# A two-block transformer kernel on one core: earlier set-up, moved half-precision splits in attention, chunk order, and where expert weights are applied

## The chip, the cores and the metric

The kernel runs on one NeuronCore of one Trainium2 chip, in one launch. The metric is the device time of one execution in microseconds (us). Five engines run their own instruction streams and meet at semaphores: PE (TensorE), DVE (VectorE), ACT (ScalarE), POOL (GpSimd) and SP (SyncE, which here only issues DMAs).

## The reference

Eight sequences of 512 tokens, 128 features each, all float32. Two blocks follow one another, each of this form:

```python
xn = layernorm(x)
s = attention(xn)
g = silu(moe(xn))
x = x + s * g
```

Block 0: `attention` is softmax attention with 16 heads of 8 features, with biases and an output projection; `moe` takes the two best of 8 experts per token (F = 352, `gelu(x w1) * (x v1)`, then `w2`) and weights their outputs by the softmax of the router. Block 1: `attention` is causal linear attention without a softmax (a running sum of the outer products k v^T along the sequence, multiplied by q, then by a small matrix per head, then by Wc); its `moe` takes two of 8 experts (F = 512, `gelu(x Wi + bi) * sigmoid(x Wg + bg)`, then `Wo`, a residual and a layer norm inside the expert), with the two weights scaled to sum 1. Only the token's own two experts contribute.

## The kernel before

It is written as five hand-ordered programs, one for each engine, and the order within each is that of the text. The tokens' activations (`xres`, `attn`) stay on chip. Products that need full precision are three matmuls with a high and a low half of each operand (`split3`, L321 to L323). The stages, in time order:

- **Set-up and first norm.** SP loads `x` in two halves, then weights; POOL and DVE clear the tile `zeros`, from which the routing table `slots_x` and unused rows of `q_halves` are filled by DMA. `norm(0)` makes, sequence by sequence, statistics (DVE), a root (POOL, L755), the normalised rows (ACT, L1393), their transposes (PE, L955), the high and low halves of these (ACT, DVE) and the router's products (PE). `setup()` on DVE splits the projection weights once `ld_a` is complete.
- **Attention.** `steps()` runs a step u = -3 to 32; step u (0 to 31) treats the group of four heads g = u mod 4 of sequence b = u div 4. A step has 16 score matmuls (L1002) for u, whose exponentials ACT takes (L1277), 16 score matmuls (L1008) for u+2, whose row maxima DVE takes (L1602), and the products with v (L1103) of what ACT has finished. Steps 1 to 24 are a loop with eight bodies; the rest are written out. In the step with g = 2, PE also projects keys and queries of sequence b+2 (`project`, bank 6); ACT reads that bank in `high_half` (L1267) at its score tile (t, j) = (2, 2) and (3, 2), DVE in `low_half` (L1591) at (2, 3) and (3, 3). `keep_busy` (L1092) is a full-width matmul whose result nobody reads; it is issued in the steps that are written out. The first routing (`choices(0)` on DVE ahead of step -3, then `totals`, `positions` in step -2) sends tokens to slots: POOL scatters rows of `xn` into `slots_x` (L788) during attention, and prepares expert weights between.
- **Experts of block 0**, 23 tiles of 512 slots, 3 chunks of F each, outputs scattered back to token order (L829).
- **combine(0) and norm(1).** Per sequence: add the two rows (DVE), silu (ACT, L1411), product with `attn` (POOL, L761), add to `xres` (DVE, L1797), then norm as above.
- **Routing of block 1 and chunks.** 32 chunks of 128 tokens. `chunk(m)` on PE has the output product of chunk m-3 (L1181), the projection of chunk m+3 (L1191 to L1193), the running sum over the outer products of chunk m (L1203) and some 128-wide products. Odd chunks' outer products are made by DVE, even ones by POOL (L379), between 64 scatters (L788) into `slots_x[1]`.
- **Experts of block 1**, 23 tiles, 4 chunks of F each: ACT takes gelu and a tanh (L1332, L1335), DVE multiplies (L1721) and ends the tile before in four parts, one per chunk (`residual`, `variance`, `center`, `normalize`, L1705); POOL adds a bias to the next tile (L804) and scatters (L829).
- **combine(1)**. Per sequence: ACT scales the first row (`first_rows`, L1383), DVE adds the second times its weight (L1789), silu (L1411), product (POOL, L761), add (L1797), store.

## Time and profile before

| | us |
|---|---|
| three runs | 1140.35, 1156.39, 1164.7 (median 1156.39) |
| the profiled execution | 1153.37, of which the span 1151.4 |
| PE, DVE, ACT, POOL busy | 86%, 74%, 53%, 51% of the span |

The profile is of one execution. Lines such as L1002 are lines of the kernel before. Idle time stands in brackets with what ended it. PEclk is TensorE's granted clock as a share of full speed: 1.00 is 2.4 GHz, 0.50 is 1.2 GHz. A window's busy time on PE is the time covered by matmuls, however slow the clock makes them.

### The profile page before, as it was taken

What the parts mean: (1) busy time and instruction counts of PE and PEld (TensorE: products, weight loads), DVE (VectorE), ACT (ScalarE), POOL (GpSimd) and SP (SyncE); (2) the same over time, 40 slices, a digit from 0 to 9 for tenths busy, and PEclk for the clock granted to TensorE, in tenths of its full rate; (3) what the DMA queues carried; (4) which work ended last, traced back from release to release, by engine and by line L of the source; (5) the groups of instructions that cost most, each with busy time, mean ns of one, the idle gap of its engine ahead of it and who ended that gap; (6) DMA issues with size and microseconds to landing.
All of it is one profiled execution on the core that took longest, in us unless ns stands there. A gap on an engine that the chain in (4) does not pass through costs nothing.

```text
span 1151.4 us, 21081 instructions
## 1 busy us (share of the span) xinstructions
PE 986.5 (86%) x5622; PEld 635.3 (55%) x5624; DVE 847.4 (74%) x1872; ACT 609.4 (53%) x1186; POOL 585.2 (51%) x631
## 2 busy tenths in 40 slices
PE   4588999999999999989999935888887999999920
PEld 3432343443434344378888835655556888888820
DVE  7576699999979898245445538688883999999946
ACT  4225588787868777732223216223334666566524
POOL 6257243433533440025555545388782677767754
PEclk9656699999989999999999965699998999999975
DMA  9874334344442541236666542022243677776635
GB/s 287 290 219 145 118 99 139 116 148 153 139 154 100 163 135 53 83 107 193 189 189 178 179 115 77 27 64 67 69 150 95 195 214 200 209 212 192 185 91 160
DMA packets 121871, 169.75 MB, mean 147 GB/s; under 512 B 18561, under 2 KB 82402, under 8 KB 118626
## 3 DMA queue, kind: packets, MB, share of 16 engines
q1 hardware_dynamic: 96706, 110.94, 33.4%
q0 software_dynamic: 16672, 54.08, 13.5%
q10 hardware_dynamic: 8448, 4.20, 1.4%
q8 instruction: 19, 0.31, 0.1%
q14 instruction: 26, 0.21, 0.1%
HBM read 106.71 MB, written 63.76 MB: 148 GB/s over the span
## 4 chain that ended last, share of the span: by engine, by line
PE 64%; issue 9%; DVE 9%; DMA 6%; SPq 4%; ACT 4%; POOL 1%; another core or an unknown queue 1%; DVEq 0%; ACTq 0%; POOLq 0%
PE ps L1002 11%; PE ps L1103 11%; PE ps L1148 8%; PE ps L321 5%; PE ps L323 5%; PE ps L322 5%; PE ps L1008 3%; PE ps L1203 3%; DMA stage<-in_L_ffn_bo 3%; PE ps L1046 2%; ACT stage L1277 2%; DVE stage L1705 1%; PE ps L1121 1%; PE ps L1092 1%
## 5 line engine op out<-in xcount | busy, mean ns | idle before, releaser
L1602 DVE TENSOR_REDUCE nmax<-ps 128x1 f32<-128x512 f32 x512 | 323.4, 682 | 41.1 <-PE ps L1008 39.1
L1277 ACT ACTIVATE stage<-ps 128x512 f32<-128x512 f32 x512 | 274.2, 594 | 72.2 <-PE ps L1002 62.2
L829 POOL DMA_INDIRECT token_y<-stage,ids_now x184 | 192.8, 1048 | 139.4 <-DVE stage L1657 59.1
L1008 PE MATMUL ps<-stage,stage 32*128 32x512 f32 x512 | 193.2, 533 | 16.5 <-DMA stage<-q_halves 9.4
L1002 PE MATMUL ps<-stage,stage 32*128 32x512 f32 x512 | 177.1, 507 | 16.9 <-ACT stage L1277 13.7
L1148 PE MATMUL ps<-stage,stage 128*128 128x128 f32 (+1 forms) x1288 | 172.3, 277 | 5.5 <-DVE stage L1717 4.3
L1148 PEld LDWEIGHTS ps<-stage,stage 128*128 128x128 f32 (+1 forms) x1288 | 164.1, 191 | 22.0 <-issue 5.5
L1002 PEld LDWEIGHTS ps<-stage,stage 32*128 32x128 f32 x512 | 72.0, 192 | 175.3 <-ACT stage L1277 142.6
L788 POOL DMA_INDIRECT slots_x<-xn,pos x128 | 132.8, 1037 | 53.7 <-issue 36.8
L1103 PE MATMUL ps<-stage,stage 128*32 128x512 f32 x1024 | 146.6, 646 | 0.0
L321 PE MATMUL ps<-stage,stage 128*128 128x512 f32 x322 | 140.8, 437 | 3.6 <-issue 3.6
L323 PE MATMUL ps<-stage,stage 128*128 128x512 f32 x322 | 127.5, 396 | 0.0
L322 PE MATMUL ps<-stage,stage 128*128 128x512 f32 x322 | 126.8, 394 | 0.0
L1332 ACT ACTIVATE stage<-ps,ebcol 128x512 f32<-128x512 f32 x92 | 63.3, 689 | 83.3 <-PE ps L323 63.1
L1330 ACT ACTIVATE stage<-ps 128x512 f32<-128x512 f32 (+1 forms) x69 | 41.2, 597 | 120.0 <-PE ps L323 50.6
L1008 PEld LDWEIGHTS ps<-stage,stage 32*128 32x128 f32 x512 | 77.5, 198 | 33.6 <-DVE nmax L1602 18.7
L1717 DVE TENSOR_TENSOR stage<-ps,stage 128x512 f32<-128x512 f32 (+1 forms) x69 | 47.3, 686 | 61.9 <-PE ps L323 31.9
L1721 DVE SCALAR_TENSOR_TENSOR stage<-stage,stage 128x512 f32<-128x512 f32 x92 | 63.1, 685 | 25.4 <-ACT stage L1335 16.5
L323 PEld LDWEIGHTS ps<-stage,stage 128*128 128x128 f32 x322 | 59.6, 185 | 15.4
L321 PEld LDWEIGHTS ps<-stage,stage 128*128 128x128 f32 x322 | 60.4, 188 | 11.9 <-issue 2.3
L322 PEld LDWEIGHTS ps<-stage,stage 128*128 128x128 f32 x322 | 60.4, 187 | 7.9
L1335 ACT ACTIVATE stage<-ps,ebcol 128x512 f32<-128x512 f32 x92 | 63.2, 687 | 1.6 <-PE ps L323 0.6
(222 smaller groups left out, 1533.2 us busy)
## 6 DMA issues: line engine op xcount, KB each, us to landing
stage<-halves_w SPq DMA_DIRECT2D x23, 1024.0 KB
stage<-halves_w SPq DMA_DIRECT2D x23, 704.0 KB
stage<-slots_x SPq DMA_DIRECT2D x46, 260.0 KB
stage<-q_halves SPq DMA_DIRECT2D x32, 256.0 KB
halves_w<-stage POOLq DMA_DIRECT2D x16, 512.0 KB
k_halves<-stage SPq DMA_DIRECT2D x24, 256.0 KB
q_halves<-stage SPq DMA_DIRECT2D x24, 256.0 KB
stage<-k_halves SPq DMA_DIRECT2D x128, 48.0 KB
```

The costliest lines, as they stand in the source:

```text
L321: pe.matmul(out_ap, w_hi_ap, x_hi_ap, start=start, stop=False)
L322: pe.matmul(out_ap, w_hi_ap, x_lo_ap, start=False, stop=False)
L323: return pe.matmul(out_ap, w_lo_ap, x_hi_ap, start=False, stop=stop)
L788: pool.indirect_dma_start(out=slots_x[L], out_offset=bass.IndirectOffsetOnAxis(ap=pos[:, c:c + 1], axis=0), in_=xn[:, t, :], in_offset=Non ...
L829: pool.indirect_dma_start(out=token_y, out_offset=bass.IndirectOffsetOnAxis(ap=ids_now[:, r, q:q + 1], axis=0), in_=ysb[:, r, q, :], in_of ...
L1002: pe.matmul(ps[:, 2 + bank_of(i), :], head_rows(Ks, g, j)[:, t * P:(t + 1) * P], head_rows(Qs, g, j), start=True, stop=True).then_inc(st_m ...
L1008: pe.matmul(ps[:, (0, 1, 7)[bank_of(i)], :], head_rows(Qs, g2, j2)[:, t * P:(t + 1) * P], head_rows(Ks, g2, j2), start=True, stop=True).th ...
L1103: mm = pe.matmul(ps[32 * j:32 * j + 32, 5, :], vaug[:, even, t, 4 * g + j, :], probs[:, t % 2, j, :], start=(t == 0), stop=(t == 3))
L1148: mm = pe.matmul(ps[:, 5 + r, q * P:(q + 1) * P], hT[0:M, par, q * P:(q + 1) * P], wdn[0:M, r, f, :], start=(f == 0 and q == 0), stop=(f = ...
L1277: act.activation(probs[:, t % 2, j, :], ps[:, 2 + bank_of(i), :], ACT.Exp, scale=SCALE).then_inc(exp_set, 1)
L1332: act.activation(gact[:, par, :], ps[:, 1 + 2 * par, :], ACT.Gelu, bias=ebcol[:, r, f:f + 1])
L1602: dve.tensor_reduce(nmax[:, g % 2, at:at + 1], ps[:, (0, 1, 7)[bank_of(i)], :], AX, ALU.max, negate=True).then_inc(max_set, 1)
```

## The change

It edits nearly every stage, and leaves the loops as they are.

- **Start.** `x` comes in three parts; `ld_a` covers only four loads, the others go to `ld_b`. Unused rows of `q_halves` are filled from `vaug`, which DVE clears first; POOL clears `zeros` in 8 pieces between the first roots. The fill of `slots_x[0]` is 8 DMAs that wait for the first stored halves; the copy to `slots_x[1]` is 8 DMAs, issued after POOL's `routing()`. Projection, `high_half` and `low_half` of sequence 0 stand earlier in `norm(0)`. `choices(0)` is spread between the reductions of step -2, totals and positions move to step -1.
- **Attention.** 14 `keep_busy` matmuls ahead of step 0; `keep_busy` only for u < 1 and u > 28; `high_half` and `low_half` one or a few score tiles later; SP loads a group before it stores halves.
- **combine(0).** A dummy silu ahead; the first sequence's product on DVE.
- **Routing of block 1.** Chunk 0 ahead of the positions, 14 instead of 24 matmuls between, positions in bank 0.
- **Chunks.** The output product behind the projection on PE, and the copy of q, k, v ahead of the output's copy on ACT. POOL makes outer products 0 to 3 before the scatters, then 4 to 28; DVE makes number 30.
- **Experts of block 1.** The token's weight is applied in the tile: ACT scales each row block of the output in place (`weighted`, four 128x128 copies per tile), the scatter waits for it. DVE copies the weights (`wrow`, `wnow`).
- **combine(1).** Both rows are added as they are (DVE), silu, product and add on DVE; nothing on POOL, no scaling on ACT.

```diff
-            for n in range(2):
-                sp.dma_start(xres[:, 16 * n:16 * n + 16, :],
+            for n, (b0, b1) in enumerate(X_PARTS):
+                sp.dma_start(xres[:, QT * b0:QT * b1, :],
...
+            sp.wait_ge(vaug_const, 1)
+            sp.dma_start(q_halves[:, :, 24:32, :].rearrange("b h r c -> (b h) (r c)"),
+                         vaug.rearrange("p a t h r -> p (a t h r)")).then_inc(ld_b, 16)
...
             def empty_slots():
-                pool.wait_ge(zero_set, 1)
-                pool.wait_ge(q_zero_set, 2)
+                pool.wait_ge(halves_out, 96)
+                pool.wait_ge(zero_set, len(SLOT_PARTS))
...
-                        if L == 1 and t % 4 == 2 and m < TOK_TILES:
+                        if L == 1 and t % 4 == 2 and m < TOK_TILES - 2:
                             outer(m)
...
+                    if isinstance(u, int) and u == 0 and t == 0:
+                        pe.wait_ge(vaug_set, 1)
+                        for _ in range(14):
+                            keep_busy(u)
...
             def keep_busy(u):
-                if isinstance(u, int):
+                if isinstance(u, int) and (u < 1 or u > 28):
...
             def chunk(m, s, k, now):
-                if now(-3):
-                    pe.wait_ge(y1T_set, m - 2)
...
                     bank, xs[:, r, 1, :], w[0], start=False, stop=True).then_inc(qkv_mm, 1)
+                if now(-3):
+                    pe.wait_ge(y1T_set, m - 2)
...
-                        if (t, j) == (2, 2) and now.next:
+                        if (t, j) == (2, 3) and now.next:
                             high_half(b + 2, 0, 6)
-                        if (t, j) == (3, 2) and now.next:
+                        if (t, j) == (3, 3) and now.next:
                             high_half(b + 2, 1, 6)
...
+                        if L == 1 and f < 2 and not first:
+                            weighted(i - 2, r, (2 * f, 2 * f + 1))
+                        if L == 1 and last and f == 3:
+                            weighted(i - 1, 1 - r, range(4))
+                def weighted(i, r, part):
+                    act.wait_ge(y_set[1], i + 1)
+                    for q in part:
+                        act.activation(ysb[:, r, q, :], ysb[:, r, q, :], copy_f, scale=wnow[:, r, q:q + 1]
+                                       ).then_inc(rows_weighted, 1)
...
-            def first_rows(L, b):
...
+            act.activation(rden[:, 0, 0:1], half[:, 0:1], ACT.Silu)
...
+            act.wait_ge(slots_zero, N_SLOT)
...
                         if (t, j) == (0, 0) and now.halves:
+                            low_half(b + 2, 1, 6)
+                        if (t, j) == (3, 0) and now.next:
                             low_half(b + 2, 0, 6)
...
+                    dve.wait_ge(ids_set[1], i + 1)
+                    dve.tensor_copy(wnow[:, r, :], wrow[:, r, :])
...
-                        ins = dve.scalar_tensor_tensor(zg[:, r, q, :], yg[:, b % 4, 1, q, :],
-                                                       wsel[:, b * QT + q, 1:2], zg[:, r, q, :], ALU.mult, ALU.add)
+                    dve.tensor_tensor(zg[:, r, :, :], yg[:, b % 4, 0, :, :], yg[:, b % 4, 1, :, :], ALU.add
+                                      ).then_inc(z_ready[L], 1)
+                def product(b):
+                    dve.wait_ge(silu_set[L], b + 1)
+                    ins = dve.tensor_tensor(sg[:, r, :, :], sg[:, r, :, :], rows_of(attn, b), ALU.mult)
```

Three places show how instructions move.

On ACT, in the loop's body for g = 2, around the two reads of bank 6 (`stage_9` is the high half, `stage_1` the exponentials; ISA and REGISTER_ALU rows prepare waits). Before:

```order
L1277 ACTIVATE stage_1<-ps 128x512
L1264 ISA
L1266 REGISTER_ALU
L1267 ACTIVATE stage_9<-ps,cols 128x512
L1276 REGISTER_ALU
L1277 ACTIVATE stage_1<-ps 128x512
L1275 REGISTER_ALU
```

Changed:

```order
L1303 REGISTER_ALU
L1304 ACTIVATE stage_1<-ps 128x512
L1291 ISA
L1293 REGISTER_ALU
L1294 ACTIVATE stage_9<-ps,cols 128x512
L1302 REGISTER_ALU
```

Before, one more exponential of the same t stands behind the read (then L1275 opens the next t); now the read stands behind the fourth exponential, and L1302 opens the next t.

On PE, the start of step 0 (L1086 and L1113 transpose v; L1002 and L1029 are the scores of step 0, L1008 and L1035 those of step 2). Before:

```order
L1008 MATMUL ps<-stage_12,stage_13 128x512 x4
L1086 MATMUL ps<-ident,stage_2 128x128 x4
L1002 MATMUL ps<-stage_13,stage_12 128x512
L1008 MATMUL ps<-stage_12,stage_13 128x512
L1002 MATMUL ps<-stage_13,stage_12 128x512
```

Changed:

```order
L1035 MATMUL ps<-stage_12,stage_13 128x512 x4
L1113 MATMUL ps<-ident,stage_2 128x128 x4
L1119 MATMUL ps<-xT_hi,wq_hi 128x512 x14
L1029 MATMUL ps<-stage_13,stage_12 128x512
L1035 MATMUL ps<-stage_12,stage_13 128x512
L1029 MATMUL ps<-stage_13,stage_12 128x512
```

Fourteen full-width matmuls stand between the transposes and the first scores.

On PE, one chunk in the loop over chunks (`wcomb` marks the output product, `w_hi` and `w_lo` the projection, `causal` the running sum). Before:

```order
L1233 MATMUL ps<-ident,stage_5 128x128
L1181 MATMUL ps<-wcomb,stage_6 128x128
L1188 REGISTER_ALU
L1191 MATMUL ps<-w_hi,stage_1 128x384
L1192 MATMUL ps<-w_lo,stage_1 128x384
L1193 MATMUL ps<-w_hi,stage_1 128x384
L1197 REGISTER_ALU
L1203 MATMUL ps<-stage_8,causal 128x512 x2
```

Changed:

```order
L1260 MATMUL ps<-ident,stage_5 128x128
L1208 REGISTER_ALU
L1211 MATMUL ps<-w_hi,stage_1 128x384
L1212 MATMUL ps<-w_lo,stage_1 128x384
L1213 MATMUL ps<-w_hi,stage_1 128x384
L1219 MATMUL ps<-wcomb,stage_6 128x128
L1232 MATMUL ps<-stage_8,causal 128x512 x2
```

The output product has moved past three matmuls, which stood behind it and its wait.

## Rows read from the trace of the kernel before

**Rows 1.** The page: span, one engine's total, granted clock in 40 slices.

```profile
span 1151.4 us, 21081 instructions
...
PE 986.5 (86%) x5622; PEld 635.3 (55%) x5624; DVE 847.4 (74%) x1872; ACT 609.4 (53%) x1186; POOL 585.2 (51%) x631
...
PEclk9656699999989999999999965699998999999975
```

**Rows 2.** Windows by stage: start:end, length, busy of each engine, clock, DMA.

```profile
48.84:81.96 33.12, 25.81 (x65) 11.99 (x66) 22.97 (x42) 3.76 (x9) 12.46 (x19) 0.50 0.87 282
81.96:134.30 52.34, 47.83 (x200) 15.88 (x198) 33.22 (x57) 27.82 (x56) 29.70 (x37) 0.58 0.41 123
...
341.00:487.30 146.30, 143.21 (x917) 58.73 (x913) 114.30 (x205) 117.90 (x231) 42.89 (x49) 1.00 0.34 110
...
744.90:866.00 121.10, 106.57 (x461) 69.03 (x461) 100.67 (x107) 38.91 (x121) 99.54 (x79) 0.99 0.28 86
869.70:1105.60 235.90, 226.09 (x1380) 196.16 (x1380) 205.29 (x594) 138.31 (x208) 155.33 (x154) 0.98 0.63 183
1105.60:1151.40 45.80, 0.00 (x0) 0.00 (x0) 19.79 (x44) 16.21 (x41) 18.37 (x15) 0.50 0.54 146
```

**Rows 3.** Timelines of DVE and PE at the start: start, length, instruction, [idle before <-what ended it].

```profile
15.71 0.18 DVE L1464 CAST wr<-wrout 128x16 fp32r<-128x16 f32 x1 [2.51 <-DMA br_bc<-in_L_ffn_br]
...
19.34 1.11 PE L955 MATMUL ps<-ident,xn 128*128 128x128 f32 x4 [4.62 <-ACT xn L1393]
```

**Rows 4.** Transfers of the first 80 us: issue, KB, median us to landing.

```profile
slots_x<-stage POOLq DMA_DIRECT2D x1, 5980.0 KB, 21.1
...
q_halves<-stage SPq DMA_DIRECT2D x1, 2048.0 KB, 24.1
```

**Rows 5.** Timeline of PE where the clock rises, step 2.

```profile
126.46 0.63 PE L323 MATMUL ps<-xT_hi,wq_lo 128*128 x1
...
132.81 0.39 PE L323 MATMUL ps<-xT_hi,wq_lo 128*128 x1
```

**Rows 6.** Windows of single steps, one with g = 0, one with g = 2.

```profile
195.37:207.53 12.16, 12.16 (x88) 5.37 (x89) 11.16 (x20) 9.64 (x20) 5.03 (x7) 1.00 0.30 96
...
218.17:232.28 14.11, 12.33 (x75) 4.98 (x75) 11.95 (x22) 10.19 (x21) 5.77 (x7) 1.00 0.43 131
```

**Rows 7.** Timelines of ACT and PE in that step with g = 2.

```profile
231.22 0.69 ACT L1267 ACTIVATE stage<-ps,cols 128x512 fp32r<-128x512 f32 x1 [1.53 <-PE ps L323]
...
228.28 0.49 PE L1002 MATMUL ps<-stage,stage 32*128 32x512 f32 x1 [0.92 <-ACT stage L1277]
```

**Rows 8.** Groups by line, chunks (744.9 to 866): count | busy, mean ns | idle before.

```profile
L788 POOL DMA_INDIRECT slots_x<-xn,pos x64 | 67.7, 1058 | 32.4 <-issue 16.4 <-DVE pos L1584 14.7 <-POOL xn L777 0.8
...
L379 POOL TENSOR_TENSOR stage<-stage 128x1024 f32<-128x1024 f32 x14 | 31.4, 2244 | 1.7 <-ACT stage L1361 1.2 <-issue 0.2
...
L1181 PE MATMUL ps<-wcomb,stage 128*128 128x128 f32 x62 | 15.1, 326 | 12.5 <-issue 6.6 <-ACT stage L1374 5.5 <-ACT stage L1368 0.4
```

**Rows 9.** Groups by line, experts of block 1 (869.7 to 1105.6).

```profile
L1332 ACT ACTIVATE stage<-ps,ebcol 128x512 f32<-128x512 f32 x92 | 63.3, 689 | 83.3 <-PE ps L323 63.1 <-issue 12.0 <-DMA ebcol<-ebias 5.1
...
L1705 DVE SCALAR_TENSOR_TENSOR stage<-stage,everstd,stage 128x128 f32<-128x128 f32 x88 | 56.0, 695 | 0.0
```

**Rows 10.** Timelines of DVE, `normalize` beside and without POOL's bias addition.

```profile
1001.49 2.83 DVE L1705 SCALAR_TENSOR_TENSOR stage<-stage,everstd,stage 128x128 f32<-128x128 f32 x4
...
1105.63 1.14 DVE L1705 SCALAR_TENSOR_TENSOR stage<-stage,everstd,stage 128x128 f32<-128x128 f32 x4 [0.42 <-POOL everstd L810]
```

**Rows 11.** Timelines of ACT and DVE in combine(1): first scaling, a table load, last addition.

```profile
1119.68 1.28 ACT L1383 ACTIVATE stage<-stage,wsel 128x128 f32<-128x128 f32 x4 [20.01 <-DMA stage<-token_y]
...
1122.78 1.28 ACT L1411 ACT_TABLE_LOAD   x1
...
1142.40 2.33 DVE L1797 TENSOR_TENSOR xres<-xres,stage 128x512 f32<-128x512 f32 x2 [1.15 <-POOL stage L761]
```

**Rows 12.** Groups by line in combine(0) with norm(1) (672.1 to 726.2), the product.

```profile
L761 POOL TENSOR_TENSOR stage<-stage,attn 128x512 f32<-128x512 f32 x8 | 10.7, 1342 | 13.1 <-ACT stage L1411 13.1
```

More of the change, by code:

```diff
@@ L189, in build @@
         NZ = TILES * TILE // P
+        SLOT_PARTS = [(a, min(a + 12, NZ)) for a in range(0, NZ, 12)]
+        N_SLOT = 16 * len(SLOT_PARTS)
         LOADS_AT, LOADS = 12 * SEQ, 8 * F1 + 14 * D + 8 * DX
@@ L244, in build @@
         stages[-1].close()
-        ld_x = [sem(f"ld_x{n}") for n in range(2)]
+        ld_x = [sem(f"ld_x{n}") for n in range(3)]
         ld_a = sem("ld_a")
@@ L350, in chunk_head, with chunk_steps @@
                 step(m, m, 0, lambda n, m=m: 0 <= m + n < TOK_TILES)
-        def chunk_steps(eng, step):
-            for m in range(0, 4):
+        def chunk_steps(eng, step, first=0):
+            for m in range(first, 4):
                 step(m, m, 0, lambda n, m=m: 0 <= m + n < TOK_TILES)
@@ L844, in experts @@
                             rows(k * 2 + r - 1, 1 - r)
-                    for i in range(TILES - 2, TILES):
-                        rows(i, i % 2)
+                    rows_of_tile(TILES - 2, 1)
+                    scatter(TILES - 2, 1, range(2))
+                    rows_of_tile(TILES - 1, 0)
+                    scatter(TILES - 2, 1, range(2, 4))
+                    scatter(TILES - 1, 0)
                     return
@@ L892, in _ @@
             experts(1)
-            for b in range(SEQS):
-                gated(1, b)
         @block.tensor
@@ L1174, in chunk @@
             def chunk(m, s, k, now):
-                if now(-3):
-                    pe.wait_ge(y1T_set, m - 2)
-                    if now(0):
-                        pe.wait_ge(qT_set, m + 1)
-                    pe.matmul(ps[:, 5, P:2 * P], y1T[:, (s - 3) % 2, :], wcomb[:, :], start=True, stop=True
-                              ).then_inc(out1_mm, 1)
                 if now(3):
@@ L1193, in chunk @@
                     pe.matmul(bank, xs[:, r, 1, :], w[0], start=False, stop=True).then_inc(qkv_mm, 1)
+                if now(-3):
+                    pe.wait_ge(y1T_set, m - 2)
+                    if now(0):
+                        pe.wait_ge(qT_set, m + 1)
+                    pe.matmul(ps[:, 5, P:2 * P], y1T[:, (s - 3) % 2, :], wcomb[:, :], start=True, stop=True
+                              ).then_inc(out1_mm, 1)
                 if now(0):
@@ L1813, in combine @@
                     if 1 <= b < SEQS + 1:
+                        if b == 1:
+                            product(0)
                         add(b - 1)
```

306 lines of the change are left out of this document (174 added, 132 removed).

## The prediction

> **What bounds the kernel now.** I read the page first. PE is busy for 86% of the span, DVE for 74%, ACT and POOL for about half [rows 1]: PE bounds most of it, but not evenly, so I went on by stage [rows 2], and in each stage to its timeline.
>
> The line of granted clocks [rows 1] (a digit is 28.8 us) is low from about 29 to 144 us, from 662 to 748 and at the end, with a dip near 330 us and one near 870. The first is the costly one. Steps 0 to 2 of attention (81.96 to 134.30) take 52.3 us with PE busy for 47.8 of them at a mean clock of 0.58 [rows 2]. So the work there isn't waiting for data, it is running slowly. The same two kinds of step later, at clock 1.00, take 12.16 us (g = 0) and 14.11 us (g = 2) [rows 6].
>
> The step with g = 2 is the second place. PE is busy 12.16 of 12.16 us in a step with g = 0, but 12.33 of 14.11 with g = 2 [rows 6], and the timeline shows where the rest goes: ACT stops in order at its read of the projection (1.53 us, ended by PE's L323), and PE's next score then waits 0.92 us for ACT's exponential [rows 7]. The reader should see a circle: ACT stands in line behind a matmul that PE hasn't reached, and PE's scores wait for the exponentials behind ACT's read.
>
> In the chunks PE is busy 106.6 of 121.1 us, POOL for 99.5 [rows 2], yet POOL is the fuller one: its 64 scatters have 67.7 us and a gap of issue of 16.4 us in sum, its 14 outer products 31.4 us [rows 8], together 115.5. PE's wait there (L1181 for ACT 5.5 us, issue 6.6) is less than it looks, since the next experts wait for the last scatter. The experts of block 1 keep PE busy 226 of 236 us and DVE 205 [rows 2]. In combine(1) PE has nothing to do for 45.8 us [rows 2].
>
> **The change, part by part.** The sum is against the profiled run's own 1153.37 us, 0.3% under the median of 1156.39.
>
> *Start, -3 us (-10 to +4).* Before, DVE stops 2.51 us for the last broadcast that `ld_a` counts, and PE's next transposes stop 4.62 us behind it [rows 3]. Only four small loads are waited for now, and the projection comes after three sequences, not six, so all that follows it could be some 7 to 10 us earlier. Against this, 5980 KB of slots now start only after the first halves are stored, take 21.1 us [rows 4], and ACT may not enter `steps` before; and the 14 matmuls ahead of step 0 take up to 14 x 0.63 = 8.8 us at the low clock [rows 5] unless PE waits for the maxima anyway. Steps -2 and -1 took 33.1 us with PE busy for 25.8 [rows 2], so about 7 us of waiting can cover them. I take a small gain. The first routing's spread over steps -2 and -1 and the later scatters cost nothing: POOL is busy 42.9 of 146.3 us in the second half of attention [rows 2], so a start of the scatters some 25 us later is made up; without that cover those 25 us would come back at the experts.
>
> *Steps 0 to 2, -12 us (-17 to 0).* At the full clock they would take 12.16 + 12.16 + 12.5 (g = 2 without its stall) = 36.8 us, 15.5 under 52.3. What the rows show is that the clock came up during the full-width products of a projection: L323 lasted 0.63 us at 126.46 and 0.39 at 132.81 [rows 5], after which the clock stayed at 2.4 GHz. The change puts 14 full-width matmuls in a row ahead of step 0. I take off 3.5 us, for the time until the clock rises and for one dip like that near 330 us [rows 1]. The Trainium skill ("TensorE: Matmul & The Clock Gate", What's actually happening) says that the throttled state is the default and that activity releases it; by that rule the clock rises here, and the trace's [rows 5] agrees.
>
> *Steps with g = 2, -8 us (-11 to -2).* ACT's reads move behind the fourth exponential of their t, DVE's behind others. PE's idle time of 14.11 - 12.33 = 1.78 us is the most to be had; 1.6 is taken, as DVE is busy 11.95 in that step [rows 6] and would bind next. Five such steps lie in the full-clock stretch (u = 6, 10, 14, 18, 22): 5 x 1.6 = 8. If ACT still arrives ahead of PE, a third is left.
>
> *`keep_busy` in steps 25 to 28, -2.5 us (-4 to 0).* 24 matmuls go, six in each step. PE is busy 143.2 of 146.3 us in that stretch [rows 2], so they count, but DVE's 11.16 us against a step of 12.16 [rows 6] allows 4 x 1.0 at most. *Last scatters of block 0*, -0.5.
>
> *combine(0), -2.4 us (-3 to 0).* A load of ACT's table takes 1.28 us [rows 11] and stands on the first sequence's path; the dummy silu has it done while the rows are being fetched. The first product on DVE instead of POOL (1.34 us there [rows 12]) saves about 1.1 with its handover.
>
> *Routing and chunks, -2.5 us (-8 to +1).* PE's product no longer stands ahead of the projection; that frees up to 5.5 + 6.6 = 12.1 us of PE's waiting [rows 8], hidden as long as POOL is full. POOL loses one product (2.24 us) and gains two copies of the weights (under 1 us together). Chunk 0 ahead of the positions: about -1.
>
> *Experts of block 1, +2.5 us (0 to +31).* ACT gets four scaled copies per tile, 1.28 us [rows 11]. Before L1332 it waits 63.1 us for PE over some 69 instances, 0.9 us each [rows 9], and the copies stand two by two (0.64) behind two chunks out of four: hidden if `normalize` is there in time. DVE gains two small copies per tile, some 0.3 us, on 205 of 236 us [rows 2]. I take 0.1 us a tile. Last scatters, split by row: -1.
>
> *combine(1), -6 us (-9 to -4).* Each sequence loses 1.28 us of scaling on ACT and the product's trip through POOL, the first also the table load [rows 11]. Rows come by DMA at a pace that does not change, so I don't take all: 1.28 + 1.28 at the front, and the drain behind the last arrival shortens by the rest, about 3.5.
>
> Here the Trainium skill ("SBUF — State Buffer", SBUF: two separate sides) has a rule for both stages: a DVE instruction with two SBUF inputs and a GpSimd one that reads SBUF exclude each other for the whole instruction. `normalize` does last 2.83 us beside POOL's addition and 1.14 alone [rows 10]; by this rule combine(1), without POOL, gains more than I take, and the experts keep their long `normalize` with ACT now behind it.
>
> Sum: -3 - 12 - 8 - 2.5 - 0.5 - 2.4 - 2.5 + 2.5 - 1 - 6 = -35.4, so 1118 us.
>
> **Rivals.**
>
> *The clock does not hold.* The 14 matmuls raise it, and the narrow score matmuls lose it again, as they kept it at 0.58 on average before with PE 91% busy. For it: steps 0 to 2 themselves [rows 2]. Against it: the same steps kept 1.00 for 146 us later [rows 2]. Then the 12 us are not had: 1130; with the 14 matmuls uncovered, up to 1134.
>
> *Experts of block 1 become bound by the circle DVE, ACT, PE* (the other side). The first pair of copies waits for `normalize`, which stands behind DVE's product of the last chunk and lasts 2.83 us beside POOL [rows 10]. The wait blocks the following gelu; if normalize comes late by its stretch, 1.69 us, and the copies add 0.64 to ACT against a slack of 0.9, a tile loses 1.4 us, and 22 tiles 31: 1147. If the second pair stalls as much, 62: 1178. It decides from 1.7 us a tile, where all of the gain is gone. Against it: ACT is busy only 138 of 236 us, and the copies stand one chunk after `normalize`.
>
> *Waits only move.* In g = 2 the read meets another full queue, and the start is held by the slots' 21.1 us: 8 and 3 us are not had: 1129.
>
> *More than I took.* The start earns its 10 us, the chunks turn out to follow PE, combine(1) gives 9: 1118 - 7 - 6 - 3 = 1102, and 1097 with the clock at its best.
>
> **How the numbers follow.** Forecast 0.50 (its own range 1106 to 1127); clock does not hold 0.20; waits only move 0.10; more 0.14; experts bound 0.06. The low case reaches 1097, the clock's rival 1134 and a little of the experts' case 1136: 1097 to 1136 leaves out some 2 in 10. About 2% is what a measurement of this kernel tells from no change; 2% under the median is 1133. Below it lie the forecast, more, most of the waits' case and half of the clock's case, 0.81; within 2% the rest of these and a part of the experts' case, 0.15; over it 0.04.
>
> **What would show it.** Right: PEclk of 1.00 from about 80 us on, steps 0 to 2 in 37 to 41 us; no gap over 0.5 us before PE's scores in steps with g = 2, which last 12.5 us; POOL's row of scatters still without waits in the chunks, PE waiting there; no ACT scaling in the last stage and its length under 40 us. Wrong: a clock of 0.50 in steps 0 to 2; the experts of block 1 over 240 us with ACT waiting for `normalize`; the first scores of step 0 later than 84 us.

## The result, and the profile of the changed kernel

The changed kernel takes 1119.38 us in the median of ten runs (1106.45 to 1124.56), the kernel before 1151.15 in ten (1140.35 to 1164.7). The ratio is 0.9712, with a 95% interval of 0.9664 to 0.9759: faster by 2.9%, 32 us. The forecast was 1118, range 1097 to 1136. The time came out as forecast; several of the terms that make it up did not.

The profiled execution of the changed kernel took 1109.08 us, which is among the shortest of its runs. Its page, lines that answer to [rows 1]:

```profile
span 1107.3 us, 21244 instructions
...
PE 971.5 (88%) x5606; PEld 631.3 (57%) x5608; DVE 853.1 (77%) x1897; ACT 621.4 (56%) x1248; POOL 585.4 (53%) x644
...
PEclk9559999999999999999999965699997999999995
```

PE is busy for 15 us less (which counts slow matmuls too), and idle for 29 us less. The clock is back at 2.4 GHz by the fourth slice instead of the sixth. The windows by stage, as [rows 2]: step -2, step -1, steps 0 to 2, the scatters of block 1, the tiles of its experts, the last stage.

```profile
36.25:60.13 23.88, 14.25 (x29) 6.23 (x28) 19.12 (x37) 1.79 (x3) 0.61 (x2) 0.50 0.66 270
60.13:82.05 21.92, 18.80 (x53) 10.55 (x52) 10.32 (x22) 2.27 (x6) 6.50 (x10) 0.53 0.45 135
82.05:117.10 35.05, 32.87 (x208) 13.36 (x207) 32.27 (x57) 27.88 (x55) 4.95 (x10) 1.00 0.55 181
...
716.30:834.60 118.30, 103.89 (x453) 64.25 (x450) 109.13 (x101) 36.27 (x121) 99.27 (x78) 1.00 0.28 86
...
867.48:1077.00 209.52, 200.85 (x1245) 175.41 (x1243) 191.33 (x604) 146.12 (x276) 154.06 (x152) 0.99 0.65 191
1077.00:1107.28 30.28, 0.00 (x0) 0.00 (x0) 15.04 (x24) 6.52 (x10) 3.84 (x4) 0.50 0.83 219
```

To compare stage with stage I cut both traces at the same events: the first exponential of steps 0 and 3, the last exponential, the first and last scatter of tokens or slots of a block, the last addition of combine(0); each cut is the start of that instruction. "Again" is a second profiled execution of the same kernel, from the experiments below.

| from one cut to the next, us | before | again | changed | again |
|---|---|---|---|---|
| start to step 0 | 81.96 | 82.28 | 82.05 | 81.52 |
| steps 0 to 2 | 52.34 | 44.58 | 35.05 | 40.59 |
| step 3 to the last exponential | 352.38 | 352.21 | 342.36 | 344.94 |
| to the last token scatter of block 0 | 191.75 | 192.32 | 191.47 | 190.95 |
| to the last addition of combine(0) | 36.95 | 36.92 | 34.43 | 34.51 |
| to the first slot scatter of block 1 | 29.82 | 29.84 | 30.96 | 30.75 |
| to its first token scatter | 150.60 | 150.05 | 151.16 | 150.58 |
| to its last token scatter | 217.19 | 217.62 | 213.59 | 215.02 |
| to the end | 38.43 | 38.51 | 26.21 | 26.30 |

Three places carry the gain: steps 0 to 2, attention behind them, and the last stage. The second routing is 1 us longer, and up to the first token scatter of block 1 nothing is gained. The start, which I expected to be 3 us shorter, is as long as it was. One caution on the cut at step 3: in the second execution of the kernel before, the granted clock stayed low until 138.58 us. Step 3 took 16.64 us there (12.00 in the first), so part of what the low clock cost stands in the next row.

**The start.** The first score matmul of step -2 comes 12.6 us earlier (36.25 against 48.84), and step 0 at the same time. The timeline of PE has both ends of this:

```profile
36.25 0.80 PE L1035 MATMUL ps<-stage,stage 32*128 32x512 f32 x3
...
54.94 0.79 PE L1035 MATMUL ps<-stage,stage 32*128 32x512 f32 x1 [3.66 <-DVE nmax L1674]
...
75.76 5.84 PE L1119 MATMUL ps<-xT_hi,wq_hi 128*128 128x512 f32 x14 [0.69 <-ACT stage L1336]
```

Step -2 now takes 23.88 us where it took 18.0 (the choices of the routing stand between DVE's maxima, and ACT waits for the fill of the slots), and the 14 matmuls take 5.84 us in full. The waits of that stretch name the cause of the 3.66 us, from its end to its source: PE waits for DVE's maximum, DVE stands behind ACT's read of the projection (L1294), and ACT waited 13.1 us for the slots.

```profile
ACT stage L1294 <- DMA slots_x<-stage: 13.1, 1, 13.1
PE ps L1035 <- DVE nmax L1674: 9.6, 7, 3.7
```

**Steps with g = 2.** One of them (u = 10), as the last of [rows 6], and ACT's reads of the projection, as [rows 7]:

```profile
200.90:214.18 13.28, 12.74 (x83) 5.16 (x84) 11.74 (x22) 10.44 (x21) 5.80 (x7) 1.00 0.37 111
```

```profile
209.79 0.69 ACT L1294 ACTIVATE stage<-ps,cols 128x512 fp32r<-128x512 f32 x1 [0.39 <-PE ps L326]
...
213.60 0.69 ACT L1294 ACTIVATE stage<-ps,cols 128x512 fp32r<-128x512 f32 x1 [0.96 <-issue]
```

ACT waits for PE 0.39 us at the first read and no longer at the second, instead of 1.12 and 1.53 us, and PE is idle for 0.54 instead of 1.78 us. But the step gains 0.8 us, not 1.6. Its window now holds 83 matmuls where it held 75: eight products with v have moved into it from the step behind, which became 0.1 us longer. The count is the same only over four steps, so these are the better comparison, from u = 10 on, in the kernel before and in the changed one:

```profile
218.17:266.85 48.68, 46.30 (x301) 19.34 (x301) 44.44 (x80) 39.15 (x79) 20.37 (x26) 1.00 0.42 132
```

```profile
200.90:248.76 47.86, 46.64 (x301) 19.32 (x301) 44.31 (x80) 39.22 (x78) 20.40 (x26) 1.00 0.44 135
```

PE's idle time fell by 1.2 us, from 2.4, and its busy time with the same 301 matmuls rose by 0.3.

**Routing and chunks.** DVE's first choice has moved ahead of the exponential. It lies now beside GpSimd's third and fourth outer products. DVE, then GpSimd:

```profile
698.32 2.06 DVE L1563 SCALAR_TENSOR_TENSOR pick<-logits,key 128x256 f32<-128x256 f32 x1
...
700.86 1.60 DVE L1575 TENSOR_TENSOR hot<-pick,kmax 128x256 f32<-128x256 f32 x1
```

```profile
697.95 4.23 POOL L382 TENSOR_TENSOR stage<-stage 128x1024 f32<-128x1024 f32 x2 [3.41 <-ACT stage L1394]
```

The later operations of this shape take 0.42 to 0.43 us, so these two lost 2.8 us. This is read from the trace; no experiment undoes it. The Trainium skill ("SBUF — State Buffer", SBUF: two separate sides) lets a DVE instruction with two inputs in SBUF and a GpSimd one that reads SBUF run only one after the other; the 2.06 and 1.60 us beside the 4.23 agree. The groups in the chunks, as [rows 8]:

```profile
L804 POOL DMA_INDIRECT slots_x<-xn,pos x64 | 74.0, 1157 | 17.7 <-issue 16.2 <-PE ps L1232 1.2 <-POOL xn L797 0.3
...
L382 DVE TENSOR_TENSOR stage<-stage 128x1024 f32<-128x1024 f32 x15 | 33.3, 2223 | 0.0
L382 POOL TENSOR_TENSOR stage<-stage 128x1024 f32<-128x1024 f32 x13 | 25.6, 1967 | 0.3
L1219 PE MATMUL ps<-wcomb,stage 128*128 128x128 f32 x64 | 15.6, 326 | 3.1 <-ACT stage L1414 2.7 <-issue 0.4
```

PE's wait at the output product fell from 12.5 to 3.1 us, and PE ends the chunks early and waits 7.3 us for the scattered slots. Beside [rows 8] GpSimd's products seem to gain 5.8 us (31.4 to 25.6) and its scatters to lose 6.3 (67.7 to 74.0). Most of that is not the change's: in the second execution of the kernel before, the same groups read

```profile
L788 POOL DMA_INDIRECT slots_x<-xn,pos x64 | 72.4, 1131 | 32.4 <-issue 16.4 <-DVE pos L1584 14.7 <-POOL xn L777 0.8
...
L379 POOL TENSOR_TENSOR stage<-stage 128x1024 f32<-128x1024 f32 x14 | 27.5, 1962 | 0.4
```

How GpSimd's time is split between the two differs between executions of one kernel; their sum does so much less (99.1, 99.9, and 99.8 in `e3` below; 99.6 in the changed kernel). Against the second execution GpSimd is rid of one product (1.96 us) and its scatters are 1.6 us longer. From the first to the last scatter it took 118.28 us, against 119.43 and 118.94 before. Behind the last scatter, 32.9 us pass up to the first token scatter (32.3 again) instead of 31.2 and 31.1; why is not shown.

**The last stage.** DVE's and GpSimd's share, as [rows 11]: additions of the two rows (L1868), products (L1874), last additions (L1885), here from the third sequence on:

```profile
1093.24 0.69 DVE L1868 TENSOR_TENSOR stage<-stage 128x512 f32<-128x512 f32 x1
1093.85 0.68 DVE L1885 TENSOR_TENSOR xres<-xres,stage 128x512 f32<-128x512 f32 x1
...
1094.45 0.68 DVE L1874 TENSOR_TENSOR stage<-stage,attn 128x512 f32<-128x512 f32 x1
...
1095.65 0.68 DVE L1885 TENSOR_TENSOR xres<-xres,stage 128x512 f32<-128x512 f32 x1
...
1103.86 0.69 DVE L1885 TENSOR_TENSOR xres<-xres,stage 128x512 f32<-128x512 f32 x1
```

A sequence takes 1.81 us. The first four sequences' rows, all issued by 1085.01 us, landed at 1087.74, 1089.55, 1091.35 and 1093.22, and each of the eight additions of two rows started within 0.1 us of the landing of its rows: the rows set this pace. The busy share of the DMA engines from 1086 to 1104 us, in 40 slices:

```profile
DMA  9999999999999999999999999999999999999997
```

DVE is as full: from the third sequence on its three instructions start 0.60 us apart with no idle time to speak of, 1.81 us together. Faster transfers alone would not shorten this stage much.

### The profile page after: what moved, and what is told of

Same layout as the page of the kernel before. It is cut to its first block and busy times, and to the rows that moved or that the text cites. A ratio compares the mean times of both kernels' runs of the same rounds, so it can differ in the third digit from the quotient of the medians.

```text
span 1107.3 us, 21244 instructions
## 1 busy us (share of the span) xinstructions
PE 971.5 (88%) x5606; PEld 631.3 (57%) x5608; DVE 853.1 (77%) x1897; ACT 621.4 (56%) x1248; POOL 585.4 (53%) x644
## 5 line engine op out<-in xcount | busy, mean ns | idle before, releaser
L848 POOL DMA_INDIRECT token_y<-stage,ids_now x184 | 183.2, 996 | 138.6 <-DVE stage L1730 63.2
L1035 PE MATMUL ps<-stage,stage 32*128 32x512 f32 x512 | 187.5, 505 | 13.9 <-DVE nmax L1674 12.4
L1029 PE MATMUL ps<-stage,stage 32*128 32x512 f32 x512 | 167.8, 480 | 9.0 <-ACT stage L1304 7.9
L804 POOL DMA_INDIRECT slots_x<-xn,pos x128 | 139.1, 1087 | 38.9 <-issue 36.9
L1029 PEld LDWEIGHTS ps<-stage,stage 32*128 32x128 f32 x512 | 68.9, 181 | 149.0 <-ACT stage L1304 118.5
L1130 PE MATMUL ps<-stage,stage 128*32 128x512 f32 x1024 | 136.4, 605 | 0.0
L1035 PEld LDWEIGHTS ps<-stage,stage 32*128 32x128 f32 x512 | 76.2, 188 | 39.6 <-DVE nmax L1674 32.5
L1359 ACT ACTIVATE stage<-ps,ebcol 128x512 f32<-128x512 f32 x92 | 63.2, 687 | 51.4 <-PE ps L326 26.5
L1798 DVE SCALAR_TENSOR_TENSOR stage<-stage,stage 128x512 f32<-128x512 f32 x92 | 72.8, 792 | 24.0 <-ACT stage L1362 17.6
L1232 PE MATMUL ps<-stage,causal 128*128 128x512 f32 x128 | 63.6, 622 | 2.7 <-POOL stage L382 2.5
```

The costliest lines, as they stand in the source:

```text
L804: pool.indirect_dma_start(out=slots_x[L], out_offset=bass.IndirectOffsetOnAxis(ap=pos[:, c:c + 1], axis=0), in_=xn[:, t, :], in_offset=Non ...
L848: pool.indirect_dma_start(out=token_y, out_offset=bass.IndirectOffsetOnAxis(ap=ids_now[:, r, q:q + 1], axis=0), in_=ysb[:, r, q, :], in_of ...
L1029: pe.matmul(ps[:, 2 + bank_of(i), :], head_rows(Ks, g, j)[:, t * P:(t + 1) * P], head_rows(Qs, g, j), start=True, stop=True).then_inc(st_m ...
L1035: pe.matmul(ps[:, (0, 1, 7)[bank_of(i)], :], head_rows(Qs, g2, j2)[:, t * P:(t + 1) * P], head_rows(Ks, g2, j2), start=True, stop=True).th ...
L1130: mm = pe.matmul(ps[32 * j:32 * j + 32, 5, :], vaug[:, even, t, 4 * g + j, :], probs[:, t % 2, j, :], start=(t == 0), stop=(t == 3))
L1798: dve.scalar_tensor_tensor(hT[:, par, :], gsig[:, par, :], 1.0, gact[:, par, :], ALU.add, ALU.mult).then_inc(h_set[L], 1)
```

## The experiments

`e1`, `e2` and `e4` to `e7` have two executions each (medians 1112.5, 1118.31, 1126.52, 1113.15, 1120.28 and 1124.9 us), too few to tell such differences by the time, so the argument goes by the stages of their profiles.

### Is it the 14 matmuls that give steps 0 to 2 the full clock?

**Taken away.** `e1` drops the piece with them, `e2` keeps seven:

```diff
-                        for _ in range(14):
+                        for _ in range(7):
```

> The changed kernel without the 14 full-width matmuls ahead of step 0. If these hold the clock (theory): step 0 starts about 5.8 us earlier (the matmuls' own length), but steps 0 to 2 run at a clock near 0.5 to 0.7 and take 48 to 53 us instead of 35.1; the time is 8 to 12 us longer than the changed kernel's. If the clock rises for another reason (rival: the shorter queue of waits in steps -2 and -1, or chance), steps 0 to 2 stay at 35 to 37 us and the time falls by about 6 us.

> The changed kernel with 7 instead of 14 matmuls ahead of step 0. If what they do is to bring the clock up before the scores: either half as many do it too (steps 0 to 2 at 35 us, about 3 us gained), or they don't and steps 0 to 2 take 45 us or more. If the matmuls are irrelevant: 35 us and 3 us gained, as with none.

Without them, step 0 began at 75.86 us instead of 82.05, and steps 0 to 2 took 36.8 us: the first theory falls in this run. The clock came up at 82.2 us under the scores alone. With seven, it came up at 79.6, fell at 83.0, came back at 106.9, and steps 0 to 2 took 44.4.

**Added to the kernel before, alone.** `e3` adds the same piece ahead of step 0.

> The kernel before with only these 14 matmuls added. Theory: steps 0 to 2 fall from 52.3 to 37 to 39 us (the step with g = 2 keeps its stall of 1.6), the start is up to 6 us later, so the time falls by 8 to 15 us. Rival (it takes the earlier set-up as well): steps 0 to 2 stay above 48 us and the time rises by up to 6.

Step 0 began at 88.2 instead of 82.0, steps 0 to 2 took 42.0, and the time was the same: 1151.35 against 1152.81, ratio 0.9992 (0.9947 to 1.0036). That lies between the theory (37 to 39 us) and its rival (above 48): what the matmuls gave to the steps they took from the start.

**Spread out.** `e9` has no row of 14, but one full-width matmul behind each score matmul of steps -2 and -1 (and the two edits of `e10`, below).

```diff
                             pe.matmul(ps[:, (0, 1, 7)[bank_of(i)], :], head_rows(Qs, g2, j2)[:, t * P:(t + 1) * P],
                                       head_rows(Ks, g2, j2), start=True, stop=True).then_inc(s_mm, 1)
+                            if isinstance(u, int) and -2 <= u < 0:
+                                pe.matmul(ps[:, 5, :], wq_hi[:, 0, :], xT_hi[:, 0, :], start=True, stop=True)
```

> The changed kernel with the output product ahead of the projection, ACT's wait for the filled slots moved to step -1, and instead of the 14 matmuls in a row one unread full-width matmul behind each of the 32 score matmuls of steps -2 and -1 (7 us at the full clock, 14 at half, beside some 12 us in which PE waits there). If a denser PE ahead of step 0 brings the clock up and keeps it: it rises before 75 us, steps 0 to 2 take 35 us, and step 3 starts at 110 us (117 with the 14 matmuls when the clock held). If it is chance: it falls again, 42 to 50 us, step 3 at 118 to 126 us.

Neither in full: 43.1 us for the steps is what chance was to give, but step 3 began later than either. Windows of steps -2 and -1, and of 0 to 2:

```profile
36.27:92.83 56.56, 56.56 (x99) 24.65 (x98) 31.04 (x58) 4.07 (x9) 6.82 (x12) 0.50 0.44 164
92.83:135.90 43.07, 41.12 (x208) 14.63 (x208) 32.77 (x57) 27.98 (x56) 9.64 (x17) 0.72 0.52 161
```

The records of PE cover all of the 56.56 us, and it stays at 1.2 GHz; the clock came up at 117.0 us. Step 3 began at 135.9, and the median was 1133.22. But covered is not full, as the ends of matmuls are modelled: in this alternation of 32-row and 128-row matmuls one starts every 0.72 us, in the row of 14 of the changed kernel every 0.43 us before the clock rises.

```profile
85.36 0.79 PE L1030 MATMUL ps<-stage,stage 32*128 32x512 f32 x1
86.08 0.80 PE L1033 MATMUL ps<-xT_hi,wq_hi 128*128 128x512 f32 x1
86.81 0.79 PE L1030 MATMUL ps<-stage,stage 32*128 32x512 f32 x1
```

The Trainium skill ("TensorE: Matmul & The Clock Gate", What's actually happening) says that activity releases the throttle. The row of 14 agrees; the alternation, which works PE less densely, did not release it in these 56.56 us.

**The kernel before, and the changed one, once more.**

> The kernel before itself, for a second look at its start. If the low clock in steps 0 to 2 is its rule: 48 to 53 us again, step 3 at 130 to 135 us. If it was chance in the profiled execution: 36 to 44 us and step 3 at 118 to 126 us; then the start's part of the difference is not the change's.

> The changed kernel itself, for comparison with the last on the same chip and for one more look at the start: steps 0 to 2 at 35 us if the clock holds after the 14 matmuls (it did in three of four runs), 45 if not. Stages: from the end of attention to the end 648 to 653 us.

The kernel before took 44.6 us for steps 0 to 2, less than the 48 to 53 that a rule would give and more than the 36 to 44 of chance alone. The changed one took 40.6: the clock rose at 79.8 and fell from 103.7 to 117.3. All profiled starts together, with those of the experiments below:

| matmuls ahead of step 0 | step 0 begins, us | steps 0 to 2 take | step 3 begins |
|---|---|---|---|
| kernel before | 81.96, 82.28 | 52.3, 44.6 | 134.3, 126.9 |
| kernel before and 14 | 88.17 | 42.0 | 130.2 |
| changed, 14 in a row (six runs) | 80.05 to 83.75 | 35.05, 35.06, 35.07, 35.08, 40.6, 44.8 | 115.1 to 128.5, mean 119.6 |
| changed, 7 | 79.76 | 44.4 | 124.2 |
| changed, none (three runs) | 74.62 to 75.92 | 36.8, 43.1, 50.0 | 112.7 to 124.7, mean 118.8 |
| changed, 32 spread | 92.83 | 43.1 | 135.9 |

With the row of 14 the clock rose each time within the row or as it ended, and held through the three steps in four of six runs of the changed kernel. Without it, it rose only in the steps, at 82.2, 100.1 and 102.7 us, and in the last of these runs it fell again 3.4 us later, until 119.8. Over the steps that is 37.6 against 43.3 us in the mean; the row costs about 6 us of its own ahead of them, and step 3 begins no earlier. So the matmuls move time rather than save it, as far as nine runs can tell (one of either kind, `e10` and `e8`, also has ACT's wait moved, which is worth 1.3 us or more). The last exponential, where dips of the clock behind step 3 count as well, started at 465 us in the mean with the row (with `e4`, whose other edit costs 4) and at 463.5 without. That step 3 comes 11 us earlier than in the kernel before (119.6 against 130.6, the mean of its two) is left to the rest of the start, by elimination and not by an experiment of its own: without the row, step 0 itself begins 6 to 7 us earlier. The other 5 us (43.3 against 48.5 for the steps) are no more than runs of one kernel differ by. Why the clock falls again in some runs and not in others stays open.

### Is it the position of the reads that shortens the steps with g = 2?

`e4` puts ACT's and DVE's reads back.

```diff
-                        if (t, j) == (2, 3) and now.next:
+                        if (t, j) == (2, 2) and now.next:
                             high_half(b + 2, 0, 6)
-                        if (t, j) == (3, 3) and now.next:
+                        if (t, j) == (3, 2) and now.next:
                             high_half(b + 2, 1, 6)
...
-                        if (t, j) == (0, 0) and now.halves:
-                            low_half(b + 2, 1, 6)
-                        if (t, j) == (3, 0) and now.next:
+                        if (t, j) == (2, 3) and now.next:
                             low_half(b + 2, 0, 6)
+                        if (t, j) == (3, 3) and now.next:
+                            low_half(b + 2, 1, 6)
```

> The changed kernel with the reads of the projection's bank where they stood before (ACT at score tiles (2,2) and (3,2), DVE at (2,3) and (3,3)). Theory: the five steps with g = 2 from u = 6 on return from 13.2 to 14.1 us each, 4 to 5 us in all, with gaps of 0.8 to 0.9 us on PE ended by ACT's exponential. Rival (the gain in these steps comes from something else, such as fewer collisions of transfers): they stay at 13.2.

The steps u = 6, 10, 14, 18, 22 took 14.06, 14.13, 14.00, 14.11 and 14.00 us, against 13.17 to 13.28 in the changed kernel: 0.8 to 0.9 each, 4.2 in all. Over four steps from u = 10 on it is 48.63 against 47.86 us. The window of u = 10 and PE's gap in it, both as before the change:

```profile
212.78:226.90 14.12, 12.34 (x75) 4.97 (x75) 11.95 (x22) 10.20 (x21) 5.79 (x7) 1.00 0.36 100
```

```profile
222.90 0.50 PE L1029 MATMUL ps<-stage,stage 32*128 32x512 f32 x1 [0.91 <-ACT stage L1304]
```

The mechanism is shown; the size was about half of what I took.

### Does the order of the chunk's products matter, and who sets the end?

`e5` puts the output product back ahead of the projection, on PE and ACT.

```diff
             def chunk(m, s, k, now):
+                if now(-3):
+                    pe.wait_ge(y1T_set, m - 2)
...
                 if now(3):
...
-                if now(-3):
-                    pe.wait_ge(y1T_set, m - 2)
```

> The changed kernel with the output product ahead of the projection again, on PE and ACT. Theory (the scatters on GpSimd set the end of the chunks): the stretch from the first to the last scatter stays at 118.3 us within 1, only PE's wait for the loaded slots (7.3 us) shrinks, and the time does not change. Rival (PE's order counts): that stretch grows by 3 us or more. It is also one more look at whether the clock, raised by the 14 matmuls, stays up through steps 0 to 2: 35 us if it does, 42 or more if not.

From the first to the last scatter it took 116.86 us, 1.4 less than the changed kernel's 118.28 (118.1 to 118.3 in seven runs with its order). `e9` and `e10`, with the old order too, took 116.5 and 117.1. PE's wait for the slots did not shrink (7.4). The groups:

```profile
L804 POOL DMA_INDIRECT slots_x<-xn,pos x63 | 71.7, 1138 | 17.4 <-issue 16.8 <-PE ps L1232 0.3 <-POOL xn L797 0.3
...
L382 POOL TENSOR_TENSOR stage<-stage 128x1024 f32<-128x1024 f32 x13 | 25.5, 1960 | 0.3
L382 DVE TENSOR_TENSOR stage<-stage 128x1024 f32<-128x1024 f32 x15 | 23.7, 1581 | 0.0
```

So GpSimd does set the end, and the change of order costs 1.4 us instead of being neutral: with it DVE's products take 2223 ns instead of 1581, and the scatters 1157 instead of 1138. With the old order the stretch is 1.7 to 2.9 us shorter than in the three executions of the kernel before that have it (118.8 to 119.4, `e3` among them), about the product that GpSimd lost. In the changed kernel's trace the 18 scatters that overlap one of these products of DVE last 1.65 us in the mean, the other 46 last 0.97; this lengthens the scatters by 12.2 us in all, and by 10.9 in `e5` (20 scatters of 1.51 us), which is nearly the difference of the two stretches. Which of the two holds up the other isn't told apart here.

### What made the last stage so much shorter?

`e6` gives the eight products back to GpSimd and leaves the rest of the stage as changed.

```diff
                         if b >= 2:
                             add(b - 2)
-                        if 1 <= b < SEQS + 1:
-                            product(b - 1)
...
             norm_and_scatter(1)
             experts(1)
+            for b in range(SEQS):
+                gated(1, b)
```

> The changed kernel with the eight products of the last stage back on GpSimd (everything else of that stage as changed). From the last scatter to the end took 26.2 us (before: 38.4). If the trip through GpSimd and its closing drain (9.2 us past its last instruction in the kernel before) are what counted: 33 to 38 us. If the scaling on ACT and DVE was what counted (rival): 26 to 29 us. Also one more look at the clock after the 14 matmuls.

From the last token scatter to the end: 33.4 us, against 26.2 with the products on DVE and 38.4 before. So 7.2 of the 12.2 us come from taking GpSimd out. The other 5.0 belong to the rest of this stage's change, not told apart: no scaling on ACT, one addition instead of four scaled ones on DVE, and a dummy silu here too, whose table load (1.28 us from 1085.57) lies ahead of the first rows. The timelines of GpSimd and DVE:

```profile
1110.09 2.74 POOL L778 TENSOR_TENSOR stage<-stage,attn 128x512 f32<-128x512 f32 x2 [1.35 <-ACT stage L1442]
```

```profile
1105.87 1.75 DVE L1870 TENSOR_TENSOR stage<-stage 128x512 f32<-128x512 f32 x1
1107.54 1.74 DVE L1887 TENSOR_TENSOR xres<-xres,stage 128x512 f32<-128x512 f32 x1
1109.21 0.68 DVE L1870 TENSOR_TENSOR stage<-stage 128x512 f32<-128x512 f32 x1
```

Six of DVE's sixteen additions last 1.7 us instead of 0.68, beside GpSimd's products. And the program ends 7.4 us after the start of the last addition, as it did before, against 3.4 in the changed kernel. In the trace's records GpSimd closes with a drain: 9.18 us from 1111.26 here, 9.19 us from 1142.01 in the kernel before, where the last store had landed by 1147.4 and the end came at 1151.4. The record starts ahead of GpSimd's last product; what counts is that it ends 7.6 us behind the end of that product. In the changed kernel GpSimd is done at 1082.03 us and its drain ends at 1089.62, again 7.6 us later, beside other work. That is 3.9 of the 7.2 us.

### Do the weights cost anything in the experts?

`e7` is the changed kernel without the row of 14 and without ACT's scaled copies: the tokens' weights are missing from block 1's sum.

```diff
-                        if L == 1 and f < 2 and not first:
-                            weighted(i - 2, r, (2 * f, 2 * f + 1))
...
-                        pool.wait_ge(rows_weighted, i * 4 + (part[-1] + 1))
+                        pool.wait_ge(y_set[1], i + 1)
```

> The changed kernel without the 14 matmuls and without the four scaled copies per tile on ACT in the experts of block 1: the tokens' weights are left out of the second block's sum, and the scatter waits for the normalised rows alone. If the copies are hidden (theory): a tile takes 9.7 to 9.95 us, as with them (9.73 and 9.91 in two runs). If they cost: 9.6 or less. Without the 14 matmuls the clock rises in step 0 by the score matmuls alone, near 82 us, and steps 0 to 2 take 37 us if it stays, 44 or more if it falls again.

A tile took 9.99 us in the mean of tiles 2 to 20, with the copies 9.73 to 9.99 in ten runs (and 9.87 to 9.98 before, in three). The copies are hidden: leaving them out made no tile shorter, and the differences between runs are larger than any cost.

### Two attempts at a faster version

`e8`, on the changed kernel without the row of 14, moves ACT's wait for the slots and gives the outer product of chunk 28 to DVE.

```diff
-            act.wait_ge(slots_zero, N_SLOT)
...
                             act.wait_ge(vT_mm, b + 2)
+                            if isinstance(u, int) and u == -1:
+                                act.wait_ge(slots_zero, N_SLOT)
...
-                        if L == 1 and t % 4 == 2 and m < TOK_TILES - 2:
+                        if L == 1 and t % 4 == 2 and m < TOK_TILES - 4:
...
                 if isinstance(m, int) and m == 28:
+                    dve.wait_ge(kv_even_set, 14)
+                    dve.wait_ge(qkv_set, m + 1)
+                    dve.wait_ge(sum_mm, m - 3)
+                    outer_product(dve, s).then_inc(kv_even_set, 1)
```

> An attempt at a faster version: the changed kernel without the 14 matmuls, with ACT's wait for the filled slots moved from the head of its steps to step -1 (just ahead of the first write that overlaps the source of the fill), and with one more outer product (chunk 28) on DVE instead of GpSimd. Expected: step 0 starts at 72 us (75.9 without the first of these two), as PE no longer waits 3.7 us in step -2; the scatters of the second block take 116 us instead of 118.3; in all 5 to 6 us under the run without the 14 matmuls.

It was not faster: 1117.33 us in four runs, 0.9763 of the kernel before beside it. Step 0 began at 74.62, only 1.3 earlier. The scatters took 114.9 us, 3.4 less, but PE then stood still twice near the end of the chunks, for 4.0 us up to 826.49 and for 6.3:

```profile
841.48 0.79 PE L1214 MATMUL ps<-wcomb,stage 128*128 128x128 f32 x2 [6.26 <-issue]
```

From the first scatter to the first token scatter it took 154.9 us instead of 150.6. The slots were no longer late, PE was. The first wait ends just behind product 28, which DVE makes only behind chunk 27 (from 824.85 to 826.06 us). The second has no such cause: DVE's last product was done at 834.02, and the profile names nothing that PE waits for. It stays open.

`e10` keeps the row of 14, moves ACT's wait, and puts the chunks' order back as in `e5`.

> The changed kernel with two edits: the output product ahead of the projection as before (scatters of the second block took 116.9 instead of 118.3 us with it) and ACT's wait for the filled slots moved to step -1 (step 0 1.3 us earlier); the 14 matmuls stay. Expected 2 to 3 us under the changed kernel in the stages concerned, which five rounds may just not show. Steps 0 to 2: 35 us if the clock holds, as in three of four runs with the 14 matmuls.

1110.43 us in six runs (1106.6 to 1117.88), the changed kernel on the same chip 1116.45 (1109.63 to 1123.34). Against the kernel before: 0.9668 (0.9617 to 0.9719) and 0.9703 (0.9646 to 0.9759). The intervals overlap, so 6 us is not shown by the times; the stages show about 3: step 0 at 80.05 instead of 81.5 to 82.05, and 149.1 us (149.0 in `e5`) from the first slot scatter to the first token scatter instead of 150.6 to 151.2.

## Why the prediction was right, and where it was not

The time was 1119 where 1118 was forecast, and the direction held. By its steps, against the profiled executions:

- **Start, forecast -3, measured 0 (-0.8 in the second executions).** That the set-up gets 7 to 10 us shorter was right in kind (12.6 at the first scores). The step that failed is "unless PE waits for the maxima anyway": PE did not, and the 14 matmuls cost 5.8 to 6.2 us in full. Step -2 took 6 us more. I priced the fill of the slots as a risk, and it was one (13.1 us of ACT's waiting, 3.7 of PE's, 1.3 of the time when `e8` moved it).
- **Steps 0 to 2, forecast -12, measured -17.3 in the profiled pair and -10.6 by two executions each.** The failed step is the cause: "the change puts 14 full-width matmuls in a row ahead of step 0", as if these saved the time. The row raises the clock, but `e1`, `e3` and the table of starts show no net gain from it. What is gained up to step 3, 11 us by the means, is put down to the earlier set-up by elimination. The first rival (the clock does not hold) came true in two of six runs.
- **Steps with g = 2, forecast -8, measured -4.2.** (The 10 us between step 3 and the last exponential also hold 4.1 that are not the change's: in the kernel before, step 19 fell into a dip of the clock and took 16.13 us, in its second execution 11.97.) The mechanism is shown by `e4`. The term was mis-sized: I took 1.6 us of PE's idle time in the step with g = 2 as gained. Over four steps the idle time fell by 1.2 us, PE's busy time grew by 0.3 to 0.5 with the same matmuls, and 0.7 to 0.8 was left; the step takes 13.2 us, not 12.5.
- **`keep_busy`, forecast -2.5, measured -2.4** (steps 25 to 28: 48.02 to 45.64 us). **combine(0), forecast -2.4, measured -2.5.** Neither has an experiment of its own.
- **Routing and chunks, forecast -2.5, measured +1.7** (1.1 and 0.6 in the table), outside the term's own range of -8 to +1. That PE's waits are hidden behind GpSimd held, and "POOL loses one product" held too: with the old order the stretch of the scatters is about 2 us shorter (`e5`, `e9`, `e10`). The failed step is that PE's product "no longer stands ahead of the projection" at no cost: the new order takes 1.4 us back, as DVE's products and the scatters last longer in it. The sum from [rows 8] also took the split of GpSimd's time in one execution for a property of the kernel. And I had read the exclusion of DVE and GpSimd into two stages and not into this one, nor into the routing, where moving the first choice put it beside the outer products.
- **Experts of block 1, forecast +2.5 and -1, measured -3.6 in the pair**, within the scatter between runs (213.6 to 218.5 us in ten runs that make the weights, 217.2 to 219.3 in three of the kernel before); no cost shown (`e7`). The rival on the other side did not occur.
- **combine(1), forecast -6, measured -12.2.** The sign and the parts were right, the term was half of it. The failed step is "Rows come by DMA at a pace that does not change": before, the DMA engines moved 198 GB/s in the mean from 1119 to 1145 us, with idle stretches, and now 304 from 1086 to 1104 with none. The drain of GpSimd behind the end, 3.9 us, was not in the sum at all.

The sum of the pair is -44, not -35, since the changed kernel's profiled execution is one of its fastest; the medians differ by 32. That 1118 came out rests on misses that cancel: 6 us too little in the last stage and 5 in the experts, against 4 too much in the steps with g = 2, 4 in routing and chunks, and 4 in the start with steps 0 to 2 (-15 forecast, -11 by the means).

## What to carry to other kernels

When work moves off an engine that shares something with another, add up the stage's time again with both side by side: here one product less on GpSimd saved its 2 us, and a new order of PE's products, free by the sum, took 1.4 of them back. Look at which engine finishes the program and what it still does after its last instruction; taking GpSimd out of the last stage was the surest gain of all these edits. And one profiled execution is no measure of a stage that depends on the clock, where the same kernel took 35 to 45 us for the same three steps, nor of how two engines that exclude each other share the delay (scatters of 67.7 or 72.4 us in the same kernel).

## What the runs showed of the hardware that was not expected

- GpSimd's closing drain ends 7.6 us behind its last instruction, in each of four executions whose last stage uses it and in the changed kernel alike; in those four (record of 9.2 us) it ends the program.
- A scatter of GpSimd that overlaps an outer product of DVE (two inputs in SBUF) lasts 1.65 us in the mean, the others 0.97 (changed kernel, 18 and 46 of 64).
- With 128-row and 32-row matmuls in alternation, one starting every 0.72 us, PE stayed at 1.2 GHz for 56.56 us (`e9`); fourteen 128-row ones in a row, 0.43 us apart, were followed by 2.4 GHz in seven of seven runs.
- In some traces the granted clock has no record ahead of its first rise, and the windows then show 1.00: in `e1` the matmuls at 76.5 us last 0.79 us, the length they have at 1.2 GHz, in a window that reads 1.00. The length of a known matmul tells the level there:

```profile
76.50 0.79 PE L1024 MATMUL ps<-stage,stage 32*128 32x512 f32 x1 [0.26 <-ACT stage L1299]
```
